# A graph layer with a GRU on one core: the update gate kept in PSUM, another order of the gate products and of the step, gathers without a bound, root taken from the sums of squares

**Profiler page.** How to read it: one execution, slowest core, us unless ns; L and a number is a source line. 1 busy time by engine, 2 the same in 40 slices (tenths; PEclk the granted TensorE clock), 3 DMA queues, 4 the chain that set the end, 5 groups by cost and what they waited for, 6 DMA issues and landing times. The chain is left out here.

```text
span 1007.1 us, 15054 instructions
## 1 busy us (share of the span) xinstructions
PE 832.4 (83%) x3848; PEld 526.4 (52%) x3848; DVE 886.7 (88%) x1820; ACT 789.3 (78%) x1629; POOL 709.0 (70%) x611
## 2 busy tenths in 40 slices
PE   1167899889989989989979989989889899898970
PEld 1034555655655655555555565555565465565650
DVE  4759899989989989999899899899899899898871
ACT  1178789889889879888878878978978978888950
POOL 5777057787877877777777787777787777773214
PEclk9989999999999999999999999999999999999996
DMA  4243334344253253253253434344425325335110
GB/s 130 75 135 129 112 112 149 105 139 156 83 169 128 82 181 117 94 170 118 89 176 117 142 122 125 121 137 141 157 83 171 126 87 181 119 83 171 59 46 35
DMA packets 46143, 122.65 MB, mean 122 GB/s; under 512 B 14866, under 2 KB 17880, under 8 KB 39694
## 3 DMA queue, kind: packets, MB, share of 16 engines
q1 hardware_dynamic: 27022, 103.87, 29.8%
q0 software_dynamic: 19072, 18.33, 7.5%
HBM read 83.02 MB, written 40.37 MB: 123 GB/s over the span
## 5 line engine op out<-in xcount | busy, mean ns | idle before, releaser
L425 POOL DMA_INDIRECT XG<-in_x,GIDX x400 | 484.4, 1211 | 166.5 <-issue 118.5
L1109 PE MATMUL GATE<-HT,DW 128*128 128x512 f32 x800 | 380.4, 608 | 43.5 <-DVE U L582 28.8
L431 POOL DMA_INDIRECT out<-RES,FIRST_SIDX x196 | 220.6, 1125 | 113.0 <-issue 58.8
L920 ACT ACTIVATE XN<-X,SHIFT,RSTD 128x64 f32<-128x64 f32 x800 | 275.2, 431 | 0.6
L1109 PEld LDWEIGHTS GATE<-HT,DW 128*128 128x128 f32 x800 | 142.4, 192 | 209.7 <-issue 150.1
L1145 PE MATMUL EP<-ROWP,MST 128*128 128x128 f32 x392 | 85.0, 302 | 32.0 <-DVE MX L618 31.6
L920 ACT ACTIVATE NN<-U,DB 128x512 f32<-128x512 f32 x100 | 71.9, 719 | 39.0 <-DVE U L582 39.0
L1164 PE MATMUL EP<-SW,HOT 128*128 128x256 f32 x392 | 100.6, 379 | 0.0
L529 DVE BATCH_NORM_STATS2 STATS<-X 128x6 f32<-128x128 f32 x400 | 85.7, 284 | 10.9 <-DMA X<-in_x 9.4
L1145 PEld LDWEIGHTS EP<-ROWP,MST 128*128 128x128 f32 x392 | 66.5, 213 | 37.0 <-issue 37.0
L1100 PE MATMUL TIN<-ID,XN 128*128 128x128 f32 x400 | 64.3, 284 | 23.6 <-ACT XN L920 23.5
(11 more groups left out here) (170 smaller groups left out, 1380.9 us busy)
## 6 DMA issues: line engine op xcount, KB each, us to landing
SEG<-seg_rows SPq DMA_DIRECT2D x25, 1536.0 KB
X<-in_x SPq DMA_DIRECT2D x25, 1024.0 KB, 7.5
out<-OUT SPq DMA_DIRECT2D x25, 1024.0 KB, 5.1
XG<-in_x,GIDX POOLq DMA_INDIRECT x400
parked<-RES SPq DMA_DIRECT2D x25, 256.0 KB
out<-RES,FIRST_SIDX POOLq DMA_INDIRECT x196
ATT<-attr_rows SPq DMA_DIRECT2D x75, 30.0 KB
attr_rows<-X SPq DMA_DIRECT2D x1, 750.0 KB
```

Source lines behind the costliest of these rows:

```text
L425: pool.indirect_dma_start(XG[b.slot][:, t, w, :], None, x, bass.IndirectOffsetOnAxis(GIDX[:, at:at + 1], 0), bounds_check=bound, oob_is_er ...
L431: pool.indirect_dma_start(out, bass.IndirectOffsetOnAxis(index[:, at + t:at + t + 1], 0), results[:, t, :], None, bounds_check=bound, oob_ ...
L920: return act.activation(out_, in_, func, **kw)
L1109: mm(GATE[:, g, :], DW[:, g, :], HT[c % 2][:, :], start=True, stop=True).then_inc(q["gates_done"], 1)
```

**Starting point.**

| | before |
|---|---|
| median of 3 runs | 1010.22 us (1008.71 to 1012.56) |
| profiled execution, its own time | 1008.81 us |
| its span, first to last instruction | 1007.1 us |
| mean granted TensorE clock | 0.973 |
| TensorE busy | 832.4 us (83%) |
| VectorE busy | 886.7 us (88%) |
| ScalarE busy | 789.3 us (78%) |
| GpSimd busy | 709.0 us (70%) |
| gathers | 400, mean 1211 ns |
| scatters | 196, mean 1125 ns |

**Computes.**

```python
h = relu(layernorm(x))                       # x: (100000, 64)
m = h @ weight
# edges: m[dst], m[src] and the attributes, through W_pre
h_e = cat([m[dst] * ew, m[src] * ew, ea]) @ W_pre + b_pre
mean, mn, mx, std = segment statistics of h_e over dst
out = cat([m, agg, agg * amp, agg * amp * att]) @ W_post + b_post
gi, gh = out @ W_ih.T + b_ih, h @ W_hh.T + b_hh
r = sigmoid(i_r + h_r);  z = sigmoid(i_z + h_z)
n = tanh(i_n + r * h_n)
result = x + (1 - z) * n + z * h
```

**Change tried.** The sigmoid of the update gate is written over its own PSUM bank, and the SBUF tile SZ goes. The four products of a chunk are made in the order r, h_n, i_n, z, and that of z waits for the last reader of the bank (`y_ready`). The gathers lose `bounds_check` and `oob_is_err`; the scatters keep theirs. VectorE's operation that made the variance out of the sums of squares goes: ScalarE's square root reads the sums, with scale 1/C and bias EPS, and writes SD. The lists of VectorE, ScalarE and TensorE within a step are put in a new order.

```diff
@@ gathers, on GpSimd
-  bass.IndirectOffsetOnAxis(GIDX[:, at:at + 1], 0),
-  bounds_check=bound, oob_is_err=False).then_inc(gathered[b.slot], 16)
+  bass.IndirectOffsetOnAxis(GIDX[:, at:at + 1], 0)).then_inc(gathered[b.slot], 16)
@@ VectorE
-def variance(b):
-    after("stats_e", *(f"stats{c}" for c in range(CHUNKS)))
-    ts(VAR[...], SSQ, 1.0 / C, EPS, ALU.mult, ALU.add).then_inc(q["var_ready"], 1)
-    making("rstd", dve.reciprocal(RSTD[:, :], VAR[:, :]))
+    making("rstd", dve.reciprocal(RSTD[:, :], SD[:, :]))
-    tt(ZH[c % 2][:, :], HT[c % 2][:, :], SZ[c % 2][:, :], ALU.mult)
+    tt(ZH[c % 2][:, :], HT[c % 2][:, :], GATE[:, 1, :], ALU.mult)
-    stt(ZN[c % 2][:, :], SZ[c % 2][:, :], 1.0, NN[c % 2][:, :], ALU.subtract, ALU.mult, reverse0=True)
+    stt(ZN[c % 2][:, :], GATE[:, 1, :], 1.0, NN[c % 2][:, :], ALU.subtract, ALU.mult, reverse0=True)
@@ VectorE, head of the step
+    reset_n(i, 0)
+    input_n(i, 0)
     if old:
         add_x(p, 3)
-    if new:
-        edge_stats(n)
-    reset_n(i, 0)
-    input_n(i, 0)
-    scan(i, 0)
-    scan(i, 1)
-    keep_old(i, 0)
-    keep_h(i)
-    take_new(i, 0)
+    keep_old(i, 0)
+    take_new(i, 0)
+    scan(i, 0)
+    scan(i, 1)
+    keep_h(i)
+    reset_n(i, 1)
+    if new:
+        edge_stats(n)
+    input_n(i, 1)
...
@@ ScalarE
-    act_on(VAR[:, :], VAR[:, :], ACT.Sqrt).then_inc(q["sd_ready"], 1)
+    act_on(SD[...], SSQ, ACT.Sqrt, scale=1.0 / C, bias=EPSC[:, 0:1]).then_inc(q["sd_ready"], 1)
-    act_on(SZ[c % 2][:, :], GATE[:, 1, :], ACT.Sigmoid, bias=DB[:, 1:2]).then_inc(q["sig_z"], 1)
+def gate_z(i, c):
+    act.wait_ge(q["gates_done"], i.times(4 * CHUNKS, 4 * c + 4))
+    act_on(GATE[:, 1, :], GATE[:, 1, :], ACT.Sigmoid, bias=DB[:, 1:2]).then_inc(q["sig_z"], 1)
@@ ScalarE, head of the step and what it takes ahead for the next one
+    gate_n(i, 0)
     messages(i, 0)
     take_h(i, 1)
     messages(i, 1)
     scale_rows(i, 2)
-    gate_n(i, 0)
...
-    gates_rz(n, 0)
     take_v(n)
+    gate_r(n, 0)
     scale_rows(n, 1)
+    gate_z(n, 0)
@@ TensorE
-def gates(i, c, which=(0, 1, 2, 3)):
+def gates(i, c, which=(0, 2, 3, 1)):
-    free = (q["sig_r"], q["sig_z"], q["t_u"], q["t_u"])[g]
+    free = (q["sig_r"], q["y_ready"], q["t_u"], q["t_u"])[g]
```

More of the change, by code:

```diff
@@ L50 @@
 AR = 5
-PER_STEP = 20
+PER_STEP = 15
 assert LAST_TILES == TH
@@ L158, in gnn_kernel @@
         SR = [sb(f"SR{i}", [P, 512]) for i in range(2)]
-        SZ = [sb(f"SZ{i}", [P, 512]) for i in range(2)]
         T = sb("T", [P, 512])
@@ L167, in gnn_kernel @@
         SHIFT = sb("SHIFT", [P, GROUPS])
-        VAR = sb("VAR", [P, GROUPS + 2 * TILES])
+        SD = sb("SD", [P, GROUPS + 2 * TILES])
+        EPSC = sb("EPSC", [P, 1])
         RSTD = sb("RSTD", [P, GROUPS + 2 * TILES])
@@ L262, in gnn_kernel @@
             td_done td_copied gates_done sig_r sig_z t_u tanh_d y_ready to_done out_done
-            var_ready sd_ready
+            edge_stats_done row_stats_done sd_ready
             shift_ready xn_scaled norm_done h_kept parked_rows
@@ L405, in _ @@
             pool.memset(CARRY[:, :], 0.0)
+            pool.memset(EPSC[:, :], EPS)
             pool.memset(ONE[:, :], 1.0).then_inc(q["zeroed"], 1)
@@ L514, in edge_stats @@
                                         XG[b.slot][:, t, :, :].rearrange("p w c -> p c w"))
-                making("stats_e", last)
+                last.then_inc(q["edge_stats_done"], 1)
             def centre_edges(b):
-                after("stats_e")
+                dve.wait_ge(q["edge_stats_done"], b.times(1, 1))
                 wait(dve, q["h_kept"], b.times(1))
@@ L530, in row_stats @@
                                         X[b.par][:, 2 * k:2 * k + 2, :].rearrange("p g c -> p c g"))
-                making(f"stats{c}", last)
-            def variance(b):
-                after("stats_e", *(f"stats{c}" for c in range(CHUNKS)))
-                ts(VAR[:, :].rearrange("p (k w) -> p k w", w=2), SSQ, 1.0 / C, EPS, ALU.mult, ALU.add).then_inc(q["var_ready"], 1)
+                last.then_inc(q["row_stats_done"], 1)
             def rstd(b):
@@ L573, in reset_n @@
                 dve.wait_ge(q["sig_r"], i.times(CHUNKS, c + 1))
-                dve.wait_ge(q["gates_done"], i.times(4 * CHUNKS, 4 * c + 3))
+                dve.wait_ge(q["gates_done"], i.times(4 * CHUNKS, 4 * c + 2))
                 making("t", stt(T[:, :], GATE[:, 2, :], DB[:, 2:3], SR[c % 2][:, :], ALU.add, ALU.mult))
@@ L579, in input_n @@
                 after("t")
-                dve.wait_ge(q["gates_done"], i.times(4 * CHUNKS, 4 * c + 4))
+                dve.wait_ge(q["gates_done"], i.times(4 * CHUNKS, 4 * c + 3))
                 wait(dve, q["tanh_d"], i.times(CHUNKS, c - 1))
@@ L588, in keep_old @@
                 wait(dve, q["to_done"], i.times(CHUNKS, c - 1))
-                tt(ZH[c % 2][:, :], HT[c % 2][:, :], SZ[c % 2][:, :], ALU.mult)
+                tt(ZH[c % 2][:, :], HT[c % 2][:, :], GATE[:, 1, :], ALU.mult)
             def take_new(i, c):
                 dve.wait_ge(q["tanh_d"], i.times(CHUNKS, c + 1))
-                stt(ZN[c % 2][:, :], SZ[c % 2][:, :], 1.0, NN[c % 2][:, :], ALU.subtract, ALU.mult, reverse0=True)\
+                stt(ZN[c % 2][:, :], GATE[:, 1, :], 1.0, NN[c % 2][:, :], ALU.subtract, ALU.mult, reverse0=True)\
                     .then_inc(q["y_ready"], 1)
@@ L681, in step @@
                 done[0] = 0
+                reset_n(i, 0)
+                input_n(i, 0)
                 if old:
                     add_x(p, 3)
+                keep_old(i, 0)
[4 more added lines that the diff above has]
+                reset_n(i, 1)
                 if new:
                     edge_stats(n)
-                reset_n(i, 0)
-                input_n(i, 0)
-                scan(i, 0)
-                scan(i, 1)
-                keep_old(i, 0)
-                keep_h(i)
-                take_new(i, 0)
+                input_n(i, 1)
                 if new:
-                    centre_edges(n)
                     row_stats(n, 0)
-                reset_n(i, 1)
-                input_n(i, 1)
+                keep_old(i, 1)
+                take_new(i, 1)
                 if old:
                     post_scaled(p)
-                keep_old(i, 1)
-                means(i)
+                if new:
+                    row_stats(n, 1)
                 if old:
                     post_sum(p)
-                take_new(i, 1)
-                variances(i)
-                if new:
-                    row_stats(n, 1)
-                variances_up(i)
+                means(i)
                 if new:
                     row_stats(n, 2)
-                    row_stats(n, 3)
-                    variance(n)
                 reset_n(i, 2)
-                if new:
-                    coefficients(n)
-                    rstd(n)
+                variances(i)
                 input_n(i, 2)
-                add_x(i, 0)
+                variances_up(i)
                 if old:
@@ L721, in step @@
                 keep_old(i, 2)
+                if old:
+                    edge_input_n(p, 0)
+                if new:
+                    coefficients(n)
+                    row_stats(n, 3)
+                add_x(i, 0)
+                if new:
+                    centre_edges(n)
+                    rstd(n)
+                    shifts(n)
+                take_new(i, 2)
                 if new:
                     weights(n)
[L724 to L733, removed]
                 if old:
@@ L736, in step @@
                     edge_input_n(p, 1)
+                add_x(i, 1)
+                if new:
+                    weighted(n)
+                reset_n(i, 3)
+                input_n(i, 3)
+                keep_old(i, 3)
+                if old:
+                    edge_mix_less(p)
+                    edge_mix_times(p)
                 take_new(i, 3)
                 if old:
-                    edge_mix_less(p)
+                    edge_mix_plus(p)
                 add_x(i, 2)
                 if old:
-                    edge_mix_times(p)
-                    edge_mix_plus(p)
                     edge_residual(p)
@@ L851, in _ @@
             dve.sem_inc(q["flags_made"], 1)
-            variance(b0)
             rstd(b0)
@@ L934, in roots @@
                     b = i.next()
-                    act.wait_ge(q["var_ready"], b.times(1, 1))
-                    act_on(VAR[:, :], VAR[:, :], ACT.Sqrt).then_inc(q["sd_ready"], 1)
+                    act.wait_ge(q["edge_stats_done"], b.times(1, 1))
+                    act.wait_ge(q["row_stats_done"], b.times(CHUNKS, CHUNKS))
+                    act_on(SD[:, :].rearrange("p (k w) -> p k w", w=2), SSQ, ACT.Sqrt, scale=1.0 / C, bias=EPSC[:, 0:1])\
+                        .then_inc(q["sd_ready"], 1)
             def scale_rows(i, c):
@@ L951, in take_h, with gate_r @@
                 act_on(HT[c % 2][:, :], TIN[:, :], ACT.Relu).then_inc(q["td_copied"], 1)
-            def gates_rz(i, c):
+            def gate_r(i, c):
```

(46 more changed lines are left out.)

**Predicted.** GpSimd and VectorE were taken to bound the steady part. The period falls from 36.7 to GpSimd's 35.9 us, about 19 us over 23 blocks, plus 3 us for cheaper gathers: 988 us, between 968 and 1008 us.

**Outcome.** The kernel now needs 0.9% less time.

| | before | after |
|---|---|---|
| median | 1010.52 us (1008.71 to 1012.56) | 1000.78 us (1000.69 to 1002.88) |
| ratio | | 0.991, 95% interval 0.989 to 0.993 |
| profiled execution, its own time | 1008.81 us | 1002.88 us |
| its span | 1007.1 us | 1001.2 us |
| gathers, mean | 1211 ns | 1028 ns |

The account below looks back on a forecast made before the run.

Parts of the forecast that it names:

- The circle between GpSimd and VectorE: Steady blocks: GpSimd gathers after the residual, VectorE needs them at a step's head; asking some 8 us later removes both waits.
- GpSimd's list of 35.9 us a block is the limit left over: Steady blocks: with the waits gone, GpSimd's busy and issue time sets the period, down from 36.7 to 35.9 us.
- VectorE would allow about 34.8 us: Steady blocks: VectorE's busy time and loop's end without the variance would permit about 34.8 us, leaving 1.9 us to spare.
- The worth of the wait for gathers: Steady blocks: ending the circle of waits takes 0.8 us off each of 23 blocks, about 19 us.
- The variance, 0.4 us a block: VectorE's list: dropping the variance operation saves it 0.4 us a block.
- z in PSUM gives little: Update gate: keeping z in PSUM saves no instruction; its product waits for a last reader early in the step; little expected.
- The strongest way to the other side: Step's head: serial sigmoid, tanh, message copies, scans stall VectorE 1.5 us a block beyond its spare, 1030 us; slower: chance 0.13.

**Why the prediction was wrong: the new order gave back most of what the other parts gained.**

The main cause of the measured outcome: the change holds two parts that gain 2.4% together, and an order that costs 1.5%. The step of the prediction that failed: it gave VectorE 34.8 us a block, so 1.9 us to spare under the period of 36.7 us, and put what the new order itself costs VectorE at nothing in the sum. VectorE had no such room. It set the pace, and the new order's waits for ScalarE, 17.4 us in 600 us or 1.1 us a block, made the period 36.7 us where bound and root alone had brought it to 36.0 us. With the bound of the gathers removed alone the kernel took 996.0 us against 1012.7 on the same chip (0.984). With the root taken from the sums of squares as well it took 988.4 us (0.976). The whole change is at 0.991. The difference is some 15 us. The update gate in PSUM most likely has some 2.5 us of it, as the change with that gate back in SBUF is at 0.9885; the rest is the new order. The traces say the same: from the first edge residual to the last it is 834.0 us with bound and root alone, 850.3 us in a repeat of the change and 854.3 us before; the change gets the rest of its gain ahead of the first residual and behind the last.

- **The circle between GpSimd and VectorE** (gathers begin after the residual, and are asked for at the head of the step; the new order breaks it): right. In the new order VectorE asks for them 9.6 us later after the residual (8 us were forecast). It waited 9.5 us for gathers between 300 and 900 us before and none is listed after, whether the bound was gone or put back.
- **GpSimd's list of 35.9 us a block is the limit left over**: wrong. GpSimd's list shrank to 32.8 us, and to 33.1 us in the change with the bound put back, so it bounded nothing; it waited 62.9 us for VectorE's residual, 14.0 us before. The period in the change is 146.8 / 4 = 36.7 us (147.6 / 4 = 36.9 before), not 35.9.
- **VectorE would allow about 34.8 us**: mis-sized, and the reason why the new order looked free. Its own terms make 34.4 + 0.7 - 0.4 = 34.7 us. The busy time plus the loop's end leaves out 1.1 us a block of short idle times inside VectorE's list (38.8 us idle in 600 us, less 11.6 at the loop's end and 9.5 for gathers). The steps without a wait for gathers show VectorE's own pace directly: 35.6 us before, and 38.5 us for the one with the loop's end. That makes 36.3 us a block, read from the trace before with no model. Less the variance that is 35.9 us, and bound and root alone brought it to 143.8 / 4 = 36.0 us. That this equals the 35.9 us put down for GpSimd is luck, and so is that this kernel took the 988 us forecast for the whole change.
- **The worth of the wait for gathers**: the prediction took 0.8 us a block from GpSimd's 0.9 us of waiting. VectorE's own wait was 9.5 us in 16.3 blocks, 0.6 us. Each four steps have two waits for gathers, one of 2.1 us and one of 0.3 us, so little more than the one long step in four, 37.9 us, was there to be won.
- **The variance, 0.4 us a block**: right as a term. Root from the sums alone, on top of the bound's removal, was worth 7.6 us, or 0.3 us a block over 23 blocks.
- **z in PSUM gives little**: right; no step changes with it by more than 0.1 us.
- **The strongest way to the other side** (the step's head becomes a serial chain of tanh, message copies and scans): this is what happened, in a smaller size. In the change ScalarE's list puts the tanh of chunk 0 first, then the message copies, the scaled rows, the sigmoid of z and only then that of r. It ran from 570.98 to 578.57 us of the profile without a gap. VectorE waited 17.4 us for ScalarE in 600 us. When two of those waits were given work by moving three of VectorE's operations, the wait for the reset gate grew from 3.9 to 12.7 us and the steps stayed within 0.1 us. The kernel went to 998.6 us by a gain outside the steady steps.

Against the kernel with bound and root alone, the plain steps are 0.4 to 0.7 us longer in the change and the step with the loop's end 1.3 to 1.5 us longer; its loop's end falls on the first reset, the head of that chain. What stays open: the lists of VectorE, ScalarE and TensorE and the order of the products were not put back one by one. That ScalarE's run at the head holds the first 10.15 us of the step is shown by the move above. The rest of the step also stayed the same when the wait of 7.4 us for the squares of the means went (25.72 and 25.65 us): VectorE itself took 6.0 us of it back, 2.9 us in a longer limit of the variances and 3.1 us in more waiting of the input sum for the operation just ahead of it. Why the limit takes longer there is open.

**What to carry to other kernels.**

Read the pace of an engine from the steps in which it waits for nobody, not from busy time over a count: here that gave 36.3 us a block before the change, where busy time and the loop's end came to 35.1. An engine that has 1.1 us of short idle times in every block has no room for new waits, though its busy time suggests it. When a change bundles a cheaper operation with a new order, price them apart: one deleted argument gained 16.7 us alone and nothing that could be measured in the new order. And when a wait of the fullest engine is filled by moving its own work, look where the time turns up. Here one wait turned up at the next operation that needs ScalarE, so that part of the chain is on ScalarE; the other turned up in VectorE's own operations, and no list of another engine would mend that.

**What the runs showed of the hardware.**

The bound itself costs 0.05 us for a gather of 128 rows. Shortest, median and longest gather in ns, before:

```profile
L425 POOL DMA_INDIRECT XG<-in_x,GIDX x400: 991/1045/2039, 13.3 to 903.8; - x134
```

and with the bound alone gone:

```profile
L425 POOL DMA_INDIRECT XG<-in_x,GIDX x400: 938/945/1828, 13.4 to 890.2; - x134
```

That is 0.85 us for the 16 gathers of a block, where GpSimd's list went from 35.9 to 33.1 us. The rest lies in gathers of 1.5 and 2.0 us, and these begin just after certain operations of VectorE begin. Timeline before:

```profile
546.02 0.67 DVE L589 TENSOR_TENSOR ZH<-HT,SZ 128x512 f32<-128x512 f32 x1
546.04 1.52 POOL L425 DMA_INDIRECT XG<-in_x,GIDX  x1 [0.30 <-issue]
...
547.81 1.22 DVE L521 TENSOR_TENSOR EC<-XG,STATS 128x1024 f32<-128x1024 f32 x1
547.86 2.03 POOL L425 DMA_INDIRECT XG<-in_x,GIDX  x1 [0.30 <-issue]
...
549.85 0.75 DVE L575 SCALAR_TENSOR_TENSOR T<-GATE,DB,SR 128x512 f32<-128x512 f32 x1
550.20 1.00 POOL L425 DMA_INDIRECT XG<-in_x,GIDX  x1 [0.30 <-issue]
```

The gather beside EC is 1.0 us longer than the one beside T, about what EC still had to run (1.17 us). EC and ZH read two operands from SBUF; T reads one of its operands from PSUM. The whole stretch from 300 to 900 us looks the same: the 16 gathers that began during EC took 2.0 us each and the 41 that began during ZH 1.45 us on the mean, while the 70 that began during an operation with an operand in PSUM (T, U, OUT, MX) took 1.0 us, 1.05 us at the most. The Trainium skill, "SBUF — State Buffer", section "SBUF: two separate sides", says that VectorE and GpSimd share a pair of ports that one instruction holds to its end, and counts operations of VectorE with two SBUF inputs among those that take it, though only against an operation of GpSimd that reads SBUF. These rows agree with the hold by such operations (2.0 us beside EC, 1.0 us beside T); whether the gather's read of its indices makes it such an operation, no run here isolated. With z back in SBUF the gathers of the change took 1024 ns on the mean against 1031, so it wasn't the gate's place that shortened them.

The end of VectorE's loop makes its step 2.7 to 3.6 us longer than those around it, once in four blocks: 37.96 against 35.3 us with bound and root alone, 39.4 against 35.8 us in the change. No run took the loop away.
